# One TensorE pass fewer for the outer norm, the inner norm on ScalarE, y's low part from PSUM, and another order in an expert part

**Profile.** One profiled execution on the slowest core, in us unless ns is written; L12 is line 12 of the kernel. 1 busy time (PEld: TensorE's weight loads), 2 busy tenths in 40 slices (PEclk: granted clock), 3 DMA queues, 4 the chain that ended last, 5 costly groups with the idle time before them and its releaser, 6 DMA issues.

```text
span 648.6 us, 9918 instructions
## 1 busy us (share of the span) xinstructions
PE 618.2 (95%) x3068; PEld 517.0 (80%) x3068; DVE 499.6 (77%) x921; ACT 405.8 (63%) x698; POOL 309.6 (48%) x341
## 2 busy tenths in 40 slices
PE   7988999999999999999999999999999999999994
PEld 6766788877888777888777888878887787878783
DVE  6789957789867789867889788676777777767755
ACT  4684436574627582727484436688787877888853
POOL 5577403865404865214864003845554453536333
PEclk9989999999999999999999999999999999999998
DMA  7203001003001012001014013333334333434202
GB/s 256 59 1 99 0 1 37 30 1 129 2 1 65 2 34 97 0 0 65 0 62 133 1 50 130 118 110 131 98 131 132 127 129 109 129 131 143 70 1 98
DMA packets 39872, 47.18 MB, mean 73 GB/s; under 512 B 2080, under 2 KB 36640, under 8 KB 39840
## 3 DMA queue, kind: packets, MB, share of 16 engines
q1 hardware_dynamic: 39136, 45.85, 21.7%
q10 hardware_dynamic: 704, 0.93, 0.5%
HBM read 38.00 MB, written 8.78 MB: 72 GB/s over the span
## 4 chain that ended last, share of the span: by engine, by line
PE 65%; DVE 14%; issue 8%; ACT 5%; POOL 5%; DMA 2%; SPq 0%; DVEq 0%; ACTq 0%; POOLq 0%
PE A L59 14%; PE A L61 14%; PE A L60 14%; PE W L59 7%; PE W L60 7%; PE W L61 7%; DVE kt L1239 3%; PE W L1783 2%; DVE xa_lo L1409 2%; ACT kn_hi L788 2%; DMA xin<-in_x 2%; DVE kn_lo L1225 2%; DVE h_lo L1414 1%; POOL tqs L534 1%; POOL xres L578 1%
## 5 line engine op out<-in xcount | busy, mean ns | idle before, releaser
L788 ACT ACTIVATE kn_hi<-kt 128x512 fp32r<-128x512 f32 x64 | 40.4, 632 | 113.4 <-DVE kt L1239 110.6
L59 PE MATMUL A<-kn_hi,v_lo 128*128 128x512 f32 x256 | 100.8, 394 | 4.6 <-DVE kn_lo L1225 4.4
L61 PE MATMUL A<-kn_hi,v_hi 128*128 128x512 f32 x256 | 99.7, 390 | 0.0
L60 PE MATMUL A<-kn_lo,v_hi 128*128 128x512 f32 x256 | 99.7, 389 | 0.0
L649 POOL TENSOR_TENSOR w_lo<-w_raw,w_hi 128x512 fp32r<-128x512 f32 x32 | 45.6, 1427 | 65.6 <-ACT w_hi L990 65.6
L1414 DVE TENSOR_TENSOR h_lo<-h,h_hi 128x512 fp32r<-128x512 f32 x64 | 52.9, 828 | 27.8 <-ACT h L963 27.8
L962 ACT ACTIVATE h_hi<-A,b1c 128x512 fp32r<-128x512 f32 x64 | 44.8, 700 | 35.9 <-PE A L61 27.6
L1234 DVE SCALAR_TENSOR_TENSOR kt<-W,bias 128x512 f32<-128x512 f32 x64 | 43.8, 685 | 28.0 <-PE W L61 28.0
L59 PEld LDWEIGHTS A<-kn_hi,v_lo 128*128 128x128 f32 x256 | 48.0, 188 | 19.0 <-DVE kn_lo L1225 6.3
L1225 DVE TENSOR_TENSOR kn_lo<-kt,kn_hi 128x512 fp32r<-128x512 f32 x64 | 49.5, 774 | 13.6 <-ACT kn_hi L788 10.9
L59 PE MATMUL A<-xa_hi,w_lo 128*128 128x512 f32 x128 | 52.0, 406 | 5.9 <-DVE xa_lo L1409 5.7
(11 more groups left out here) (229 smaller groups left out, 1786.5 us busy)
## 6 DMA issues: line engine op xcount, KB each, us to landing
w_raw<-in_w SPq DMA_DIRECT2D x16, 1024.0 KB, 5.3
xres<-in_x SPq DMA_DIRECT2D x8, 512.0 KB, 3.5
x_dram<-xres SPq DMA_DIRECT2D x8, 512.0 KB, 3.0
xf<-x_dram SPq DMA_DIRECT2D x16, 256.0 KB, 3.8
xr<-x_dram SPq DMA_DIRECT2D x16, 256.0 KB, 2.9
out<-xr SPq DMA_DIRECT2D x14, 256.0 KB, 2.3
xin<-in_x SPq DMA_DIRECT2D x3, 1024.0 KB, 5.6
xin<-in_x SPq DMA_DIRECT2D x2, 256.0 KB, 3.7
```

Source lines behind the costliest of these rows:

```text
L59: nc.tensor.matmul(out, w_lo, x_hi, start=start, stop=False)
L60: nc.tensor.matmul(out, w_hi, x_lo, start=False, stop=False)
L61: return nc.tensor.matmul(out, w_hi, x_hi, start=False, stop=stop)
L788: nc.scalar.activation(kn_hi[:, n % KR, :], kt[:, n % 2, :], ACT.Copy).then_inc(kn_hi_ready, 1)
```

**Timings so far.**

| | before |
|---|---|
| median of three runs | 649.9 us (649.37 to 650.59) |
| the profiled execution's own time | 650.63 us |
| its span | 648.6 us |
| TensorE matmul busy (share of the span) | 618.2 us (95%) |
| VectorE | 499.6 us (77%) |
| ScalarE | 405.8 us (63%) |
| GpSimd | 309.6 us (48%) |
| mean granted TensorE clock | 0.993 |
| chain that ended last | PE 65%, DVE 14%, issue 8%, ACT 5%, POOL 5%, DMA 2% |

**Task.**

```python
def _layernorm(x, axis=-1, eps=1e-05):
    m = jnp.mean(x, axis=axis, keepdims=True)
    v = jnp.var(x, axis=axis, keepdims=True)
    return (x - m) / jnp.sqrt(v + eps)
...
x = x + _layernorm(attention(_layernorm(x), ...))       # 4 batches of 1024 tokens, 256 wide
x = x + _layernorm(ffn(_layernorm(x), ...))
...
def ffn(u):                                             # u is the outer norm of x
    x_attn = (norm(u) * ln_g + ln_b) @ attn_w + attn_b + u      # norm(u): the inner norm
    g = x_attn.reshape(2, 8, 256, 256)                  # 8 experts, 512 tokens for each
    h = gelu(einsum('metd,edf->metf', g, w1) + b1)      # 256 -> 1024
    y = einsum('metf,efd->metd', h, w2) + b2            # 1024 -> 256
    return gelu(y @ next_w + next_b)
```

**Patch.** With the two standard deviations in one factor for each token, the outer norm equals the inner norm times that factor. GpSimd computes the factor (`ratio`, 512 floats), the queue stores it to DRAM and loads it back spread over all partitions (`ratio_row`), and VectorE multiplies the transposed inner norm in PSUM by it (`x4_turned`); the outer norm is no longer computed and transposed for itself. The bias `attn_b` is added in `xa_sum`. The inner norm moves from VectorE to ScalarE. Statistics and factors of an expert's tokens are made one expert earlier than before, and the token loads, which the queue issues in order, move ahead accordingly. The full copy `y32` goes: VectorE makes y's low part from PSUM. The small product of experts 1 to 7 writes two other banks. The order within an expert changes on all engines; on TensorE both halves of `down_last` now come ahead of the next expert's `up` 0.

```diff
+        def turn_bank(e, k):
+
+            return M[k]
+
+        def attn_bank(e, d):
+
+            return M[d] if is_first(e) else M[KH + d]
+
+        def before(e, f):
+
+            return 0 if is_first(e) and f == 0 else KF * e + f - 1
...
+            def store_ratio(e):
+                sp.wait_ge(ratio_ready, e + 1)
+                with nc.allow_non_contiguous_dma(reason="512 floats, one for each token"):
+                    sp.dma_start(ratios_v, ratio[:, :, 0]).then_inc(ratio_stored, 16)
+
+            def load_ratio(e):
+                wait_apart(sp, (x0_loaded, 16), (ratio_stored, 16 * (e + 1)), (x4T_ready, 2 * e))
+                sp.dma_start(ratio_row[:, :], ratios.partition_broadcast(P)).then_inc(ratio_loaded, 16)
...
             def factors(e):
...
+                pool.wait_ge(eln_steps, n + 6)
+                nc.gpsimd.tensor_tensor(e6[:, :, :], e5[:, :, :], e4[:, :, :], ALU.mult).then_inc(e4_ready, 1)
+                nc.gpsimd.tensor_tensor(e7[:, :, :], e3[:, :, :], e4[:, :, :], ALU.mult).then_inc(eln_steps, 1)
+                pool.wait_ge(eln_steps, n + 7)
+                nc.gpsimd.tensor_tensor(ratio[:, :, :], e7[:, :, :], e2[:, :, :], ALU.mult).then_inc(ratio_ready, 1)
...
+            def inner(e):
+
+                act.wait_ge(e4_ready, e + 1)
+                act.wait_ge(etr_done, 2 * e)
                 for t in range(TH):
-                    last = nc.scalar.activation(x4[:, t, :], xf[:, t, :], ACT.Identity, bias=e6[:, t, :],
-                                                scale=e2[:, t, :])
-                last.then_inc(x4_ready, 1)
-
-            def turned(e, m):
-
-                k = m % KH
-                act.wait_ge(etr_done, 4 * e + m + 1)
-                if m >= KH:
-                    act.wait_ge(xa_ready, 2 * e)
-                    nc.scalar.activation(xa[:, k, :], bank(e, m)[:, :], ACT.Identity,
-                                         bias=col[:, C_AB + k:C_AB + k + 1]).then_inc(x4T_ready, 1)
-                else:
-                    act.wait_ge(attn_done, 2 * e)
-                    act.wait_ge(l5T_ready, 2 * e)
-                    gain, shift = col[:, C_FG + k:C_FG + k + 1], col[:, C_FB + k:C_FB + k + 1]
-                    nc.scalar.activation(l5_hi[:, k, :], bank(e, m)[:, :], ACT.Identity, bias=shift, scale=gain)
-                    nc.scalar.activation(l5T[:, k, :], bank(e, m)[:, :], ACT.Identity, bias=shift, scale=gain
-                                         ).then_inc(l5_staged, 1)
+                    last = nc.scalar.activation(l5[:, t, :], xf[:, t, :], ACT.Identity, bias=e6[:, t, :],
+                                                scale=e4[:, t, :])
+                last.then_inc(l5_ready, 1)
...
-            def y_evict(e, d):
+            def y_high(e, d):
                 act.wait_ge(next_done, 2 * e)
                 act.wait_ge(y_ready, 2 * e)
                 if d == 0:
                     act.wait_ge(y_done, e + 1)
                 else:
                     act.wait_ge(down_done, KF * (e + 1))
-                b = b2c[:, bass.ds(e * KH + d, 1)]
-                nc.scalar.activation(y_hi[:, d, :], Y[d][:, :], ACT.Identity, bias=b)
-                nc.scalar.activation(y32[:, d, :], Y[d][:, :], ACT.Identity, bias=b).then_inc(y_staged, 1)
+                nc.scalar.activation(y_hi[:, d, :], Y[d][:, :], ACT.Identity, bias=b2c[:, bass.ds(e * KH + d, 1)]
+                                     ).then_inc(y_staged, 1)
...
                     if f == 0 and not first:
-                        y_evict(e - 1, 1)
                         w2_high(e, 1)
-                        w1_high(e, 2)
+                    if f == 1 and first:
+                        act.wait_ge(kv_done, 16 * B)
+                        w2_high(e, 0)
+                        w2_high(e, 1)
                     if f == 1:
-                        if first:
-                            act.wait_ge(kv_done, 16 * B)
-                            w2_high(e, 0)
-                            w2_high(e, 1)
-                        else:
+                        if not first:
+                            w1_high(e, 2)
+                        w2_high(e, 2)
+                    if f == 2:
+                        if not first:
                             w1_high(e, 3)
-                        w2_high(e, 2)
+                        w2_high(e, 3)
+                        if not last:
+                            inner(e + 1)
                     if f == 3 and first:
                         act.wait_ge(nw_loaded, 16)
                         nc.scalar.activation(nw_hi[:, :, :], nw_raw[:, :, :], ACT.Copy).then_inc(small_hi, 1)
-                    if f == 2:
-                        w2_high(e, 3)
                     if f == 3 and not first:
                         gelu_out(e - 1)
-                    if last:
-                        continue
-                    if f == 4:
-                        outer(e + 1)
-                    if f == 5:
+                    if f == 3 and not last:
                         turned(e + 1, 0)
                         turned(e + 1, 1)
+                    if f == 6 and not last:
                         w1_high(e + 1, 0)
-                    if f == 6:
-                        turned(e + 1, 2)
-                        turned(e + 1, 3)
                 if not last:
                     w2_high(e + 1, 0)
                     xa_high(e + 1, 0)
                     xa_high(e + 1, 1)
-                y_evict(e, 0)
+                y_high(e, 0)
                 if not last:
                     w1_high(e + 1, 1)
+                    y_high(e, 1)
...
-            def inner(e):
-
-                dve.wait_ge(e4_ready, e + 1)
-                dve.wait_ge(etr_done, 4 * e)
-                for t in range(TH):
-                    last = nc.vector.tensor_scalar(l5[:, t, :], xf[:, t, :], xmv[:, t, 0:1], e4[:, t, :],
-                                                   ALU.subtract, ALU.mult)
-                last.then_inc(l5_ready, 1)
...
-            def l5_low(e):
-                for k in range(KH):
-                    dve.wait_ge(l5_staged, 2 * e + k + 1)
-                    nc.vector.tensor_tensor(l5_lo[:, k, :], l5T[:, k, :], l5_hi[:, k, :].bitcast(f32),
-                                            ALU.subtract).then_inc(l5T_ready, 1)
+            def l5_low(e, k):
+                dve.wait_ge(l5_staged, 2 * e + k + 1)
+                nc.vector.tensor_tensor(l5_lo[:, k, :], l5T[:, k, :], l5_hi[:, k, :].bitcast(f32),
+                                        ALU.subtract).then_inc(l5T_ready, 1)
+
+            def x4_turned(e, k):
+
+                dve.wait_ge(l5_staged, 2 * e + k + 1)
+                dve.wait_ge(ratio_loaded, 16 * (e + 1))
+                nc.vector.tensor_tensor(xa[:, k, :], turn_bank(e, k)[:, :], ratio_row[:, :], ALU.mult
+                                        ).then_inc(x4T_ready, 1)
 
             def xa_sum(e, d):
                 dve.wait_ge(x4T_ready, 2 * e + d + 1)
                 dve.wait_ge(attn_done, 2 * e + d + 1)
-                nc.vector.tensor_tensor(xa[:, d, :], M[d][:, :], xa[:, d, :], ALU.add).then_inc(xa_staged, 1)
+                nc.vector.scalar_tensor_tensor(xa[:, d, :], attn_bank(e, d)[:, :], col[:, C_AB + d:C_AB + d + 1],
+                                               xa[:, d, :], ALU.add, ALU.add).then_inc(xa_staged, 1)
...
             def y_low(e, d):
                 dve.wait_ge(y_staged, 2 * e + d + 1)
-                nc.vector.tensor_tensor(y_lo[:, d, :], y32[:, d, :], y_hi[:, d, :].bitcast(f32),
-                                        ALU.subtract).then_inc(y_ready, 1)
+                nc.vector.scalar_tensor_tensor(y_lo[:, d, :], Y[d][:, :], b2c[:, bass.ds(e * KH + d, 1)],
+                                               y_hi[:, d, :].bitcast(f32), ALU.add, ALU.subtract
+                                               ).then_inc(y_ready, 1)
...
-            def expert(e, first, last):
+            def expert(e, first, last, ahead):
                 for f in range(KF):
                     if f == KF - 1 and not last:
                         xa_sum(e + 1, 0)
                     h_low(e, f)
-                    if f == 0 and not first:
-                        y_low(e - 1, 1)
-                    if f == 0 and not last:
-                        xstats(e + 1)
-                    if f == 0 and not first:
+                    if f == 0 and first:
+                        last_anorm(0)
+                    if f == 1 and not first:
                         w1_low(e, 2)
-                    if f == 1 and not first:
-                        w1_low(e, 3)
                     if f == 2 and first:
                         residual(B - 1, 1, 0)
                         residual(B - 1, 1, 1)
                         astats(B - 1, 1)
-                    if f == 0 and first:
-                        last_anorm(0)
+                    if f == 2 and not first:
+                        w1_low(e, 3)
```

(156 more changed lines are left out.)

77 lines of the change are left out of this document (33 added, 44 removed).

**Outcome.** New time over old: 1.0586, so slower.

The changed kernel takes 688.5 us (median of 4 runs, 686.66 to 688.68) against 649.9 us: 1.0586 times the time before, 95% interval 1.0569 to 1.0604. It is 38.6 us slower. The profiled execution took 688.45 us, its span is 686.6 us.

A forecast was written before the change was run, and what follows sets the result against it. The prediction took TensorE to bound the expert stretch: 1.25 us saved in each of seven transitions, 8.8 us, plus 0.87 us for expert 0's transposes, makes 9.6 us off 649.9, so 640.3 us (636.5 to 645.5).

The forecast's parts named there:

- The broadcast of the factors is prepared an expert ahead and should stay hidden.: Factors' trip through the transfer queue to VectorE: claimed to be covered, with no time in the sum.
- TensorE bounds the expert, so only its own work and waits count.: Middle expert of 30.36 us, 29.48 us matmul-busy: only what TensorE stops doing or waiting for shortens it.
- The way to the other side: ScalarE and VectorE bunch around hidden tiles 2 to 4, or queued loads held: TensorE waits 1.6 us per expert, 651.5 us; slower 0.06.
- The gain of 1.25 us for each expert: Each of seven expert transitions: 0.87 + 0.88 - 0.5 us saved.
- 0.87 for the transposes: Expert stretch: one of two packs of 8 TensorE transposes disappears, 0.87 us per transition.
- 0.88 for TensorE's wait for `xa_lo` at the border: Between experts: TensorE's 0.88 us idle is covered by down products of 1.37 us moved ahead of the wait.
- 0.5 given back in a new wait for a gelu copy: Next expert's up 2 waits for the bank whose second gelu copy ends late: 0.5 us lost per expert.
- 1.37 us were forecast for the difference: Expert border: down products moved ahead of the wait for xa_lo take 1.37 us and should cover it.
- 0.87 us from the transposes at the end of the attention: Last attention batch: expert 0's transposes of the outer norm disappear, saving 0.87 us.
- the forecast 8.8 us: Seven expert transitions together: 8.8 us saved at 1.25 us each.

The follow-up runs named there:

- the last mended kernel: Changed kernel with g1 and g2 ahead of the token factors, expert 1's factors earlier in the queue, its statistics at score tile 10: 641.63 us, 0.9896 of before.

**Why the prediction was wrong.**

It said 640.3 us (636.5 to 645.5) with a chance of 0.90 for faster; the change costs 38.6 us. The main cause of the measured outcome is the order of work in GpSimd's in-order program: the factor of the last layer's norm stands behind the token factors of the expert after next and comes too late in experts 1 to 5. Each time it stops VectorE for 4.84 us and through it TensorE for 4.26 to 4.79 us. With these two small operations put first alone, the kernel took 662.5 us instead of 688.5. The second cause is the place of expert 1's factors in the transfer queue; with that alone mended it took 676.0 us. With both it took 647.3 us, 0.9958 of the time before.

- **"The broadcast of the factors is prepared an expert ahead and should stay hidden."** This is the step that failed: the sum has nothing for it. For expert 1 it was not hidden. Its row landed 12.55 us after VectorE wanted it, because its store and load stood behind other entries of the queue and the store took 10.6 us. With GpSimd's order mended the row came late again, by 3.5 us in expert 6. And preparing the factors ahead put GpSimd's wait for VectorE's statistics (made at hidden tile 5) before its work for VectorE's `gnorm`, the normalisation of the last layer's output (at hidden tile 6). From the first token factor to the end of `g2` GpSimd's small operations take 5.5 us (499.44 to 504.92), where VectorE had one `h_lo` to do in between.
- **TensorE bounds the expert, so only its own work and waits count.** True of the kernel before, where TensorE was matmul-busy for 29.48 of 30.36 us. The sum then took the waits of the old order, and one new one, as all there would be. A reordering of VectorE, ScalarE, GpSimd and the queue has to be followed on every engine; I followed the first two.
- **The way to the other side** was seen in kind (a bunch of work on ScalarE and VectorE, or the in-order queue) but priced at 1.6 us per expert and 651.5 us. The engine that held the others was a third one, and putting its order right gave back 30.6 us in five experts, 6.1 us each. A pause of TensorE costs more than its length, too: after 4.26 us of idling one matmul came after 0.59 us and six at 0.43 us each instead of 0.23.
- **The gain of 1.25 us for each expert** (0.87 for the transposes, 0.88 for TensorE's wait for `xa_lo` at the border, 0.5 given back in a new wait for a gelu copy) was right in kind and small in size: 1.52 us, both in expert 6 of the changed kernel (30.14 to 28.62 us) and in experts 2 and 3 with both orders mended (30.35 to 28.83), the quiet ones, in which TensorE has no other wait. The given-back wait measured 0.24 us, so the waits give 0.64 us, and 0.88 us are left for the transposes, as forecast. That the moved down products cover a late `xa_lo` shows in two places. In expert 6 of the changed kernel VectorE's last `h_lo` and the `xa_lo` pair still ran beside GpSimd's work (1.88 and 1.72 us, before 1.70 and 1.78), and TensorE did not wait for them. With GpSimd's order mended, in expert 1, where the pair took 4.4 us, TensorE waited 2.49 us with the old border order and 1.15 us with the new one; 1.37 us were forecast for the difference. In the quiet experts of the mended kernels the wait had another reason to go: the addition comes later there, and the two operations take 0.68 and 1.47 us. With TensorE's old order put back it did not return. The experts took 0.6 us longer all the same, as TensorE then waited 0.77 us for a gelu copy.
- **0.87 us from the transposes at the end of the attention** did not come. There TensorE waited for VectorE, which had got 1.2 us of factor products and 1.8 us of statistics more; the expert part began 1.6 to 3.1 us later than before in all five kernels that had the statistics there. With the statistics moved to a place where VectorE had been idle it began at 396.98 us, 0.5 us earlier than before.

With all three placements mended the kernel took 641.6 us, 0.9896 of before, which is close to the forecast 640.3 us. In its profiled execution 7.6 us of the forecast 8.8 us came in the seven transitions and 0.5 of the 0.87 us ahead of them. This agreement does not make the forecast right: it is that of another kernel, and partly luck, as gains of 0.9 to 1.5 us stand there beside one expert that gained nothing. The sum priced what the change removes, with the errors above, and did not price its new order.

**What to carry to other kernels.**

When work is moved an iteration ahead on an in-order engine that is far from full, look at what stands behind it there: the new wait at the head of the line is inherited by everything behind, and an engine that is 48% busy can stop the one that is 95% busy. For each moved item, write down when its input is ready and when the next item in that program is wanted by others; do the same for a transfer queue, where the entry's place decides more than its length. A chain that passes through DRAM for 2 KB needs its two issue times on paper, not only an "expert ahead".

**What the runs showed of the hardware.**

- A store of 512 floats one by one is slow for its size. The page counts 6432 packets under 512 B, against 2080 before; eight such stores are 4096 floats. In the DMA view of the changed kernel (KB each, median us to landing) the store has a median of 10.2 us to landing for 2 KB, where 256 KB of `xf` land in 2.9 us:

```profile
xf<-x_dram SPq DMA_DIRECT2D x16, 256.0 KB, 2.9
...
out<-xr SPq DMA_DIRECT2D x14, 256.0 KB, 5.4
...
ratios<-ratio SPq DMA_DIRECT2D x8, 2.0 KB, 10.2
```

  What follows in the queue is slowed as well: the result store took 2.3 us to land before and 5.4 us now. With the stores and loads of experts 1 to 7 left out it took 2.3 us again:

```profile
out<-xr SPq DMA_DIRECT2D x14, 256.0 KB, 2.3
```

- VectorE and GpSimd get in each other's way where both read SBUF: `xa_lo` took 4.40 us for two instead of 1.47 when GpSimd's addition had begun 0.24 us earlier, and GpSimd's small powers took 1.66 and 1.55 us, instead of 1.02 with VectorE idle, when a subtraction of VectorE began within 0.1 us of them. The kernel before shows it too, in one `h_lo` of 1.70 us beside an addition of 3.30 us:

```profile
482.17 3.30 POOL L644 TENSOR_TENSOR xr<-xr,g 128x1024 f32<-128x1024 f32 x1 [4.37 <-DVE g L1391]
...
484.32 1.70 DVE L1414 TENSOR_TENSOR h_lo<-h,h_hi 128x512 fp32r<-128x512 f32 x1
```

  So part of the 0.88 us that TensorE waited for `xa_lo` at the border came after a delay of this kind. The Trainium skill, "SBUF — State Buffer", section "SBUF: two separate sides", says that the two share a port pair under an exclusive lock, held for the whole instruction, which a VectorE operation with two SBUF inputs also takes against a GpSimd operation that reads SBUF. The rows agree: of the pair of 4.40 us the second half ends at 515.88 us, 0.5 us behind the end of GpSimd's `w_lo`. No run here took either operation away to prove it. It may also be what makes the times of the last mended kernel spread (640.7 to 647.3 us) where the kernel before spreads by 1.6 us; that link is argued, not shown.
- The granted clock reacts to pauses of this length. From 509.7 to 516.5 us, behind the pause of 4.26 us, the mean is 0.76, and the slow matmuls' spacing of 0.43 us for 512 columns is the lower level, 1.2 GHz; 0.23 us is the upper one, 2.4 GHz:

```profile
481.00:509.70 28.70, 24.24 (x121) 19.96 (x119) 18.14 (x39) 19.06 (x34) 12.46 (x16) 1.00 0.37 119
509.70:516.50 6.80, 6.54 (x21) 4.96 (x21) 4.38 (x6) 3.82 (x7) 1.13 (x1) 0.76 0.62 77
```

  (Windows view; the number after GpSimd's is the granted clock.) The Trainium skill, "TensorE: Matmul & The Clock Gate", section "Part 1: The HAM clock gate", says that the clock is halved when the engine has been little busy and released by activity. The trace agrees: 1.00 in the stretch that ends with the pause, slow matmuls behind it, and 0.23 us again while the engine stays busy.
